# The base tiles of the last four groups: from ScalarE and GpSimd to GpSimd alone

## What was changed

`base_tiles(g)` says how many of the 7 base tiles of group `g` ScalarE computes; GpSimd computes the others. For groups 0 to 9 it stays at 1. For groups 10 to 13 it was 5 and is now 0, so GpSimd computes all seven there: three in part 0 and four in part 1, where it computed one in each. The waits at the head of `base_act` stay in ScalarE's program, with no instruction behind them. No order of stages changes on any engine.

```diff
 ACT_TILES, ACT_FIRST, FIRST = 3, 2, 5
-BASE_TILES, LAST_TILES, LAST = 1, 5, 4
+BASE_TILES, LAST_TILES, LAST = 1, 0, 4
```

## The computation

```python
x = x + conv_block(layernorm(x, eps=1e-6))          # 1x1, 3x3 grouped, 1x1, with batch norms and ReLUs
t = tokens(x)                                       # (batch, 56*56, 128)
b = layernorm(t, eps=1e-5)                          # "base": (t - mean) / std over the 128 channels
# ffn(b): flags and nibbles read from b, three small layers (40 wide, two weight sets),
# two rounded results and a carry
out = b
out[..., 32:48] += 2.0 * one_hot_lo
out[..., 36:52] += 2.0 * one_hot_hi
out[..., 40]    += carry
t = t + out
```

## Where the time went without the edit

| | before |
|---|---|
| time, median of 3 runs (range) | 184.04 us (182.77 to 184.51) |
| the profiled execution: its own time / its span on the slowest core | 183.22 us / 181.4 us |
| spans of the 8 cores | 177.3 to 181.4 us |
| busy: TensorE / VectorE / ScalarE / GpSimd | 87% / 80% / 67% / 47% |
| chain that ended last: TensorE / ScalarE / VectorE / GpSimd | 70% / 14% / 3% / 2% |
| ScalarE base tiles (L612) on that chain | 4% of the span |
| GpSimd base tiles (L746) | 68 tiles, 36.6 us busy, mean 0.55 us |
| VectorE from 144 us on | idle 1.33 us before the reciprocal at 152.65 (released by the root on ScalarE), next idle 3.05 us before 173.17 (released by a transpose on TensorE) |
| granted TensorE clock, mean of the slowest core | 0.969 |

### Profiler output for the unedited kernel

One profiled execution on the slowest core, in us unless ns is written; L12 is line 12 of the kernel. 1 busy time (PEld: TensorE's weight loads), 2 busy tenths in 40 slices (PEclk: granted clock), 3 DMA queues, 4 the chain that ended last, 5 costly groups with the idle time before them and its releaser, 6 DMA issues.

```text
span 181.4 us, 4385 instructions; the slowest of 8 cores (177.3 to 181.4 us)
## 1 busy us (share of the span) xinstructions
PE 158.5 (87%) x1410; PEld 90.6 (50%) x1410; DVE 144.7 (80%) x642; ACT 122.2 (67%) x257; POOL 85.4 (47%) x201
## 2 busy tenths in 40 slices
PE   7919559997999999999999999999999989679650
PEld 3325223453455564648465574656555656447530
DVE  0387695489898979797979989796999897999453
ACT  3036972658597969698796968697575585787720
POOL 8367634115314839192845829194719080325000
PEclk9996996999999999999999999999999999999995
DMA  5980562053231403134250402222041120102513
GB/s 114 255 288 5 132 173 53 0 153 87 69 122 36 134 18 93 53 117 140 101 158 2 153 4 101 55 99 56 5 146 47 57 102 3 74 30 101 202 52 152
DMA packets 6582, 16.98 MB, mean 94 GB/s; under 512 B 928, under 2 KB 2848, under 8 KB 6560
## 3 DMA queue, kind: packets, MB, share of 16 engines
q1 hardware_dynamic: 6416, 16.56, 28.9%
q10 hardware_dynamic: 144, 0.15, 0.4%
HBM read 7.13 MB, written 6.42 MB: 75 GB/s over the span
## 4 chain that ended last, share of the span: by engine, by line
PE 70%; ACT 14%; DMA 6%; issue 3%; DVE 3%; POOL 2%; SPq 0%; ACTq 0%; DVEq 0%; POOLq 0%
PE p L398 19%; PE pm L469 17%; PE p L415 12%; PE p L373 6%; PE ph L455 5%; PE p L486 4%; PE pt L356 4%; ACT o_sb L612 4%; DMA x_sb<-x_dram 4%; ACT h_sb L585 3%; ACT win L573 2%; DMA win<-win 2%; ACT h_sb L639 2%; ACT zt_sb L559 2%; PE ph L432 1%
## 5 line engine op out<-in xcount | busy, mean ns | idle before, releaser
L469 PE MATMUL pm<-h_sb,late_sb 123*126 123x256 f32 (+1 forms) x168 | 39.4, 358 | 5.7 <-ACT h_sb L639 5.7
L398 PE MATMUL p<-win,late_sb 128*32 128x448 f32 x336 | 40.1, 570 | 2.2 <-DMA win<-win 1.3
L729 POOL TENSOR_SCALAR rs_sb<-stats 128x14 f32<-128x14 f32 x19 | 4.5, 238 | 74.0 <-DVE rs_sb L896 74.0
L746 POOL TENSOR_SCALAR o_sb<-o_sb,rs_sb 128x128 f32<-128x128 f32 x68 | 36.6, 550 | 0.6 <-DVE feat L943 0.6
L631 ACT ACTIVATE h_sb<-ph 123x512 f32<-123x512 f32 (+1 forms) x39 | 20.3, 520 | 18.8 <-PE ph L455 18.6
L760 POOL TENSOR_SCALAR z_sb<-x_sb,rs_sb 128x128 f32<-128x128 f32 x60 | 30.2, 516 | 2.7 <-POOL rs_sb L733 2.7
L469 PEld LDWEIGHTS pm<-h_sb,late_sb 123*126 123x126 f32 x168 | 26.2, 189 | 10.0 <-ACT h_sb L639 6.7
L585 ACT ACTIVATE h_sb<-p,bn_bias,bn_scale 64x448 f32<-64x448 f32 x28 | 20.2, 721 | 11.1 <-PE p L398 10.5
L849 DVE BATCH_NORM_STATS2 stats<-x_sb 128x6 f32<-128x256 f32 x56 | 21.7, 410 | 5.9 <-DMA x_sb<-x_dram 5.9
L415 PE MATMUL p<-w_sb,h_sb 128*64 128x128 f32 x392 | 24.5, 276 | 1.1 <-ACT h_sb L585 0.9
L415 PEld LDWEIGHTS p<-w_sb,h_sb 128*64 128x64 f32 x392 | 21.1, 137 | 5.5 <-ACT h_sb L585 4.5
(11 more groups left out here) (93 smaller groups left out, 244.3 us busy)
## 6 DMA issues: line engine op xcount, KB each, us to landing
x_sb<-x_dram SPq DMA_DIRECT2D x14, 448.0 KB, 3.9
out_dram<-o_sb SPq DMA_DIRECT2D x14, 448.0 KB, 2.5
win<-win SPq DMA_DIRECT2D x24, 114.0 KB, 2.8
late_sb<-late_dram SPq DMA_DIRECT2D x1, 544.0 KB, 9.1
win<-win SPq DMA_DIRECT2D x4, 85.5 KB, 2.5
early_sb<-early_dram ACTq DMA_DIRECT2D x1, 145.0 KB, 6.5
```

The lines of the kernel that those rows point to most:

```text
L398: last = nc.tensor.matmul(p2[32 * b:32 * b + 32, 0:NH].rearrange("p (k a) -> p k a", k=NK), v2_sb[:, h, dx + 1, HALF * o:HALF * o + HALF], ...
L469: last = nc.tensor.matmul(ph1[0:UNITS * U1, first:first + n], l1_sb[:, p], h0_sb[:, c, n * p:n * p + n], start=(p == 0), stop=(p == 1))
L746: last = nc.gpsimd.tensor_scalar(o_sb[:, v, j], o_sb[:, v, j], rs_sb[:, w, 2, NJ + j:NJ + j + 1], rs_sb[:, w, 1, NJ + j:NJ + j + 1], ALU.m ...
```

## Expected

The prediction took ScalarE to set the end in the last four groups. Removing its first block of five tiles gives 0.9 us and the last 1.7, together 2.6 us off, for 181.5 us, range 180.2 to 183.0 us.

## On the chip

New time over old: 0.9711, so faster.

| | before | after |
|---|---|---|
| time, median of 4 runs | 184.20 us (182.77 to 184.51) | 178.37 us (178.00 to 179.67) |
| ratio, 95% interval | | 0.9711, 0.9639 to 0.9782 |
| profiled execution: own time / span of the slowest core | 183.22 / 181.4 us (core 5) | 179.67 / 177.9 us (core 1) |
| spans of the 8 cores | 177.3 to 181.4 us | 172.6 to 177.9 us |

The kernel is faster by 2.9%, which is 5.3 us, the difference of the means; the medians differ by 5.8 us.

A forecast was written before the change was run, and what follows sets the result against it.

The forecast's parts named there:

- ScalarE's base tiles set the end: Last four groups: ScalarE sets the end; a step with one base tile takes 8.46 us, the first with five 9.35.
- The sum of 0.9 and 1.7 us: 0.9 us off for the first block of five ScalarE tiles, 1.7 us for the last block, before the copy of transposed features.
- GpSimd keeps ahead: Last three groups: GpSimd's 21 queued tiles end at 171.6 or 173.6 us, at least 1.4 us before VectorE's last base addition.
- 0.75 us a tile: GpSimd beside VectorE this slow or slower: last one-hot addition waits, time about 184.5 to 186 us; slower by over 1%: 0.04.
- called their work free: GpSimd's 20 extra tiles in the last four groups cost nothing, as it stays ahead of VectorE.
- 0.9 + 1.7 = 2.6 us off: The whole forecast gain: first and last block of five on ScalarE; the second and third are mostly hidden behind VectorE.
- that the change leaves alone: After the copy of the last group's features: a chain through TensorE, ScalarE and VectorE, claimed unchanged.

## Looking back

### Why the prediction was wrong

**That ScalarE's base tiles set the end was right.** The prediction said that the last steps wait for them and that the change takes them away. With five tiles of the same size put back on ScalarE alone, and GpSimd keeping all seven of its own, the kernel took 183.18 us, as the kernel before (183.31 us beside it): the whole gain was gone. The main cause of the measured gain is ScalarE's 2.02 us in each of the last four groups, which stood in front of a ReLU and a copy that TensorE waits for.

**The sum of 0.9 and 1.7 us was right for a core at full clock.** The prediction took off 0.9 us for the first block of five tiles and 1.7 us for the last one, whose time kept the copy of the last features back. The step with the first block went from 9.35 to 8.46 us, and the copy moved from 2.42 to 0.61 us behind the last operation of the features, which is 1.8 us. Of this, 0.4 us were lost again, as VectorE came to the features later. Together, from the step with the first block to the end, a core with the full TensorE clock gained 2.4 us.

**GpSimd keeps ahead: right.** Its 21 queued tiles end 3.0 us before the last of them is needed. The prediction feared 0.75 us a tile as the way to a slower kernel; the 21 took 0.48 us each. It called their work free, and that was wrong by a little: they cost 0.4 us, through VectorE. With five of the seven tiles of these groups left out on GpSimd, the stretch from the last conv3 to the end was 0.4 us shorter on each core; the times, 178.0 and 178.4 us, are too close to tell.

**The step that failed is the sum itself: "0.9 + 1.7 = 2.6 us off", read from one core and taken for the whole time.** It counts what follows the copy as a chain "that the change leaves alone", but the clock of TensorE in this chain changed, and that term stood at nothing. The page shows the slowest core of one execution, and that core had TensorE at full clock in the last steps. Four others of the same execution did not: their granted clock there was 0.68 to 0.75 in a window of 5 us, and they took 1.2 to 1.5 us longer for the same stretch. Over two traces 10 of 16 cores had this, with a mean of 0.8 us for all; after the change none of 16. It comes from the same cause, since TensorE waited for ScalarE 1.70, 1.06 and 1.70 us in three steps in a row, where after the change it waits at most 0.60 us for ScalarE and 0.99 us for anything. With extra products in these three waits of the kernel before, and ScalarE as slow as ever, all 8 cores kept the full clock and the last stretch was 28.6 to 28.7 us on each. So a second term was missing: 0.8 us as a mean, up to 1.6 us on a core.

How much of this term reaches the kernel's time is less sure. With the three waits filled the slowest core's mean clock rose from 0.958 to 0.969 (all cores: 0.970 to 0.976), and its mean span fell by 0.75 us, from 181.20 to 180.45 us. The time fell from 183.0 to 182.7 us, as means, with a ratio of 0.9983 (0.9953 to 1.0014), which can't be told from no change. And the term alone doesn't take the forecast out of its range: 184.04 less 2.4 and 0.8 is 180.8 us, where 178.4 was measured.

The Trainium skill, page "TensorE: Matmul & The Clock Gate", section "What's actually happening", says that the clock is gated between 1.2 and 2.4 GHz by how busy TensorE has been, and that the point of the change is not tied to the kernel's own course, so the same kernel can show it differently from run to run. These traces agree: 4 cores of 8 in one execution of the kernel before, and 6 in another, with the same waits to 0.02 us up to the first fall.

**A part of the miss is the measurement, and a part stays open.** The four runs of before in the first comparison have a median of 184.2 us; 25 and 17 later ones have medians of 183.3 and 183.2. A second comparison of the unchanged pair gave 0.9776 instead of 0.9711, that is 4.1 us instead of 5.3. The mean spans of the slowest core differ by 4.1 us too. Of these, 2.4 us are ScalarE's time less what VectorE gave back, and about 0.8 us is the clock, as the filled waits show on the slowest core; about 1 us is not located. Of the mean span of all cores, which differs by 3.8 us, 0.6 is not located.

The remainder may be chance of the starts. The last conv3 starts between 145.5 and 151.3 us in two traces of the changed kernel and between 147.1 and 152.8 in two of before, with means of 148.0 and 149.1; of this difference 0.9 us is the step with the first block. The late starts go with a low clock between 5 and 30 us, which both kernels have: in the changed kernel the cores with a mean of 1.00 there start it at 145.5 to 145.8 us, those with 0.80 at 150.75 and 151.33. In each of these four traces the slowest core is the one that starts this conv3 last. No run changes the start, so neither the cause of the late starts nor what they add to the remainder is shown.

### What to carry to other kernels

Read a sum from more than the slowest core: when cores with the same program take different times for the same stretch, compare their granted clock there. Here the change closed TensorE's waits, and with them went a low clock that cost 0.8 us as a mean. The work of a lightly loaded engine that stands in front of a short link of the chain can cost nearly its full duration there, whatever its share of the span (1.8 us of 2.02 at the last block, 0.9 at the first); put it on an engine whose result is needed later. Before a single profiled execution is taken as the reference, look at how far the spans of the cores lie apart: here they spread by 4 us, more than the change's direct effect.

### What the runs showed of the hardware

In the kernel before, TensorE's clock fell after one or another of three waits of 1.70, 1.06 and 1.70 us, with products between them, on 10 of 16 cores: on six after the first, on two after the second and on two after the third. The fall cost 0.9 to 1.6 us. With five dummy tiles on ScalarE one core fell twice, and its last stretch took 31.8 us. With 1.49 us of products on constants in each of the 1.70 us waits, and 1.06 in the 1.06 us wait, it stayed at 1.00 on all 8 cores.

GpSimd's tiles and VectorE's two-input operations slow each other. With 21 tiles queued VectorE's addition pair took 0.85 us instead of 0.58 and its product with the flags 0.47 instead of 0.33. A GpSimd tile took 0.57 us beside VectorE's long operations (3.96 us for 7) and 0.46 us where VectorE had short ones (1.82 us for 4). VectorE's long operations paid nothing there: the residual's addition (L909) took 1.08 us and the statistics, with one input, 0.42 us in both kernels.

The Trainium skill, page "SBUF — State Buffer", section "SBUF: two separate sides", says that VectorE with two SBUF inputs and GpSimd take turns at one pair of ports and that whoever comes second is held up for a whole instruction. The trace agrees for the small operations and for the tiles that take longer, and the price here is small: 0.4 us in all for 20 more tiles.
